# Cross attention: layer norm transposes in the banks of the transposed probabilities, and a new order of projection units

**Trace summary.** How to read it: one execution, slowest core, us unless ns; L and a number is a source line. 1 busy time by engine, 2 the same in 40 slices (tenths; PEclk the granted TensorE clock), 3 DMA queues, 4 the chain that set the end, 5 groups by cost and what they waited for, 6 DMA issues and landing times. The chain is left out here.

```text
span 3516.6 us, 41925 instructions
## 1 busy us (share of the span) xinstructions
PE 3189.1 (91%) x14480; PEld 2523.2 (72%) x14480; DVE 1833.4 (52%) x2848; ACT 1587.1 (45%) x2980; POOL 1329.1 (38%) x1355
## 2 busy tenths in 40 slices
PE   6599997999999968999999999848999799999999
PEld 5477775888888845666766676636777588888887
DVE  4577773333322225777777777747777542222221
ACT  2365553322222224666666666625666342222222
POOL 0344441333333323666656666634444211111110
PEclk8799998999999978999999999978999899999999
DMA  4322213211111122343334333331222230000111
GB/s 141 111 63 72 74 54 122 81 48 48 49 48 48 49 80 80 94 118 103 106 109 114 107 95 107 95 92 54 79 73 63 98 101 32 32 33 32 32 34 36
DMA packets 215045, 264.33 MB, mean 75 GB/s; under 512 B 78459, under 2 KB 100579, under 8 KB 214835
## 3 DMA queue, kind: packets, MB, share of 16 engines
q1 hardware_dynamic: 214835, 261.66, 25.0%
HBM read 125.12 MB, written 60.42 MB: 53 GB/s over the span
## 5 line engine op out<-in xcount | busy, mean ns | idle before, releaser
L1065 DVE TENSOR_REDUCE L1sa_nmax<-L1sa_s 128x2 f32<-128x1024 f32 x256 | 310.6, 1213 | 209.2 <-PE L1sa_s L884 209.2
L1157 POOL TENSOR_TENSOR L1sa_El<-L1sa_E,L1sa_Eh 128x1024 fp32r<-128x1024 f32 x128 | 320.4, 2503 | 148.5 <-ACT L1sa_Eh L972 142.3
L468 DVE TENSOR_TENSOR L1ff_gl<-L1ff_gf,L1ff_gh 128x512 fp32r<-128x512 f32 x128 | 95.4, 745 | 472.9 <-ACT L1ff_gh L428 472.9
L468 DVE TENSOR_TENSOR L0ff_gl<-L0ff_gf,L0ff_gh 128x512 fp32r<-128x512 f32 x128 | 97.5, 762 | 439.1 <-ACT L0ff_gh L428 439.1
L414 ACT ACTIVATE L0ff_gf<-L0ff_f,cols 128x512 f32<-128x512 f32 x128 | 88.3, 690 | 450.1 <-PE L0ff_f L94 450.1
L414 ACT ACTIVATE L1ff_gf<-L1ff_f,cols 128x512 f32<-128x512 f32 x128 | 88.3, 690 | 449.7 <-PE L1ff_f L94 449.7
L981 ACT ACTIVATE L1sa_E<-L1sa_st 128x1024 f32<-128x1024 f32 x256 | 260.3, 1017 | 45.9 <-PE L1sa_st L896 45.9
L92 PE MATMUL L0ff_f<-L0ff_hTh,L0ff_Wh 128*128 128x512 f32 x512 | 203.0, 396 | 5.8 <-POOL L0ff_hTl L235 5.8
L92 PE MATMUL L1ff_f<-L1ff_hTh,L1ff_Wh 128*128 128x512 f32 x512 | 202.9, 396 | 5.7 <-POOL L1ff_hTl L235 5.7
L972 ACT ACTIVATE L1sa_Eh<-L1sa_E 128x1024 fp32r<-128x1024 f32 x192 | 200.6, 1045 | 0.2
L94 PE MATMUL L0ff_f<-L0ff_hTl,L0ff_Wh 128*128 128x512 f32 x512 | 200.2, 391 | 0.0
(11 more groups left out here) (282 smaller groups left out, 8569.6 us busy)
## 6 DMA issues: line engine op xcount, KB each, us to landing
L1sa_OLN<-L1sa_osb SPq DMA_DIRECT2D x128, 192.0 KB, 2.7
L0ff_xs<-x SPq DMA_DIRECT2D x64, 256.0 KB, 2.9
L1sa_stack_q<-L1sa_parts_q SPq DMA_DIRECT2D x128, 128.0 KB, 2.6
L1sa_stack_k<-L1sa_parts_k SPq DMA_DIRECT2D x128, 128.0 KB, 2.6
L1ff_xs<-x SPq DMA_DIRECT2D x64, 256.0 KB, 3.4
L0ca_xs<-in_x SPq DMA_DIRECT2D x32, 256.0 KB, 3.1
L0ca_stage<-in_x SPq DMA_DIRECT2D x32, 256.0 KB, 2.8
x<-L0ca_stage SPq DMA_DIRECT2D x32, 256.0 KB, 2.0
```

The costliest lines, as they stand in the source:

```text
L468: nc.vector.tensor_tensor(gl[:, j % 2, :], gf[:, j % 2, :], f32(gh[:, j % 2, :]), ALU.subtract)\
L1065: nc.vector.reduce_max(nmax[:, h % 2, 2 * (n % 2):2 * (n % 2) + 2], s_bank[:, :, :], AX.X, negate=True)\
L1157: nc.gpsimd.tensor_tensor(El[:, n % 2, :], E[:, n % 3, :], f32(Eh[:, n % 2, :]), ALU.subtract)\
```

**Starting point.**

- median of 3 runs: 3521.89 us
- profiled execution: 3518.35 us, span 3516.6 us
- TensorE busy: 3189.1 us (91%)
- VectorE, ScalarE, GpSimd busy: 1833.4, 1587.1, 1329.1 us
- first cross attention, 116 to 545 us: TensorE busy: 386.13 of 429 us
- one image of it, 252 to 299 us: TensorE, VectorE, ScalarE, GpSimd busy: 43.84, 36.04, 27.54, 20.73 of 47 us

**Reference program.**

```python
def layernorm(x, w, b): ...        # over the last axis, eps 1e-5
# x: (8, 512, 512); ctx: (8, 77, 384); 16 heads of 32
# layer 0
xn, yn = layernorm(x, ln1_w, ln1_b), layernorm(ctx, ln2_w, ln2_b)
q = heads(xn @ Wq); k, v = heads_kv(yn @ Wkv)
p = softmax(q @ k.T * hd ** -0.5)
x = x + merge(p @ v) @ Wproj + bproj
x = x + gelu(layernorm(x, ln3_w, ln3_b) @ W1 + b1) @ W2 + b2
# layer 1
h = layernorm(x, ln1_g, ln1_b)
x = x + mha(h, h, sa_...)           # self attention, 512 keys
h = layernorm(x, ln2_g, ln2_b)
x = x + mha(h, ctx, ca_...)         # cross attention, 77 keys
h = layernorm(x, ln3_g, ln3_b)
x = x + gelu(h @ mlp_w1.T + mlp_b1) @ mlp_w2.T + mlp_b2
```

**Modification.** T leaves the list of units. Its four transposes of the next image are made at the ends of half steps 3 to 6, in the banks `t`, where they take turns with the transposed probabilities in the order of a list, `turns`; each waits until the user two turns before has been read. ScalarE, VectorE and GpSimd handle each transpose in the half step after its own. The units Q and O have a new order (O 0 and 1 before Q 0), spread over the 24 half steps, and GpSimd adds the output's bias in other half steps.

```diff
 CHUNK = (P, P, GL - 2 * P)
 CA_STEPS = G * len(CHUNK)
-CA_ORDER = ([("Q", 0, 3)] + [("T", 1, c) for c in range(KT)]
-            + [("O", -1, 0), ("Q", 1, 0), ("O", -1, 1), ("Q", 1, 1), ("O", -1, 2), ("O", -1, 3), ("Q", 1, 2)])
-CA_FIRST = [("T", 0, c) for c in range(KT)] + [("Q", 0, g) for g in range(3)]
+CA_ORDER = [("Q", 0, 3), ("O", -1, 0), ("O", -1, 1), ("Q", 1, 0), ("O", -1, 2), ("Q", 1, 1), ("O", -1, 3), ("Q", 1, 2)]
+CA_FIRST = [("Q", 0, g) for g in range(3)]
+
+T_HALVES = (3, 4, 5, 6)
 def ca_pieces():
-    quarters = [(*u, c) for u in CA_ORDER for c in range(1 if u[0] == "T" else KT)]
+    quarters = [(*u, c) for u in CA_ORDER for c in range(KT)]
     halves = [[] for _ in range(2 * CA_STEPS)]
     for i, q in enumerate(quarters):
         halves[i * 2 * CA_STEPS // len(quarters)].append(q)
...
         units += [("O", B - 1, t) for t in range(TT)]
         no = {u: i for i, u in enumerate(units)}
+
+        turns = [("T", 0, c) for c in range(KT)]
+        for b in range(B):
+            for half in range(HALVES):
+                if half % 2 == 0:
+                    turns.append(("P", b, half // 2))
+                if half in T_HALVES and exists(b + 1):
+                    turns.append(("T", b + 1, T_HALVES.index(half)))
+        turn = {u: i for i, u in enumerate(turns)}
+
         def tile_at(half):
             t = -(-2 * half // 3)
...
         SUM_BY = ("dve", "dve", "dve", "dve")
         LAST_TILE = (B - 1, 3 * (TILES - LEAD) // 2)
-        STATS, NORMS, BIAS = (13, 14, 15, 16), (19, 20, 21, 22), (1, 8, 13, 17)
+        STATS, NORMS, BIAS = (13, 14, 15, 16), (19, 20, 21, 22), (1, 3, 9, 14)
         def sum_no(b, s):
...
         def _(pe):
             def bank_free(u):
                 kind, b, i = units[u - 2]
-                if kind == "T":
-                    pe.wait_ge(x.e_hf.sem, x.e_hf.at(b, i))
-                elif kind == "Q":
+                if kind == "Q":
                     pe.wait_ge(e_ql.sem, e_ql.at(b, i))
                 else:
                     pe.wait_ge(x.e_res.sem, x.e_res.at(b, i))
+
+            def turn_bank(kind, b, i):
+                at = turn[kind, b, i]
+                if at >= 2:
+                    before, n, j = turns[at - 2]
+                    if before == "T":
+                        pe.wait_ge(x.e_hf.sem, x.e_hf.at(n, j))
+                    else:
+                        pe.wait_ge(e_pl.sem, e_pl.at(n, j))
+                return t_bank[at % 2]
+
+            def T(b, c):
+                if c == 0:
+                    pe.wait_ge(x.e_xn.sem, x.e_xn.at(b, TT - 1))
+                ln_transpose(nc, x, turn_bank("T", b, c), c, cst.ident[:, :]).then_inc(x.e_tr.sem, x.e_tr.unit)
             def piece(kind, b, i, c):
                 u = no[kind, b, i]
                 bank = pj[u % 2]
                 if c == 0 and u >= 2:
                     bank_free(u)
-                if kind == "T":
-                    if i == 0:
-                        pe.wait_ge(x.e_xn.sem, x.e_xn.at(b, TT - 1))
-                    ln_transpose(nc, x, bank, i, cst.ident[:, :]).then_inc(x.e_tr.sem, x.e_tr.unit)
-                elif kind == "Q":
+                if kind == "Q":
                     if i == 0 and c == 0:
                         pe.wait_ge(x.e_hl.sem, x.e_hl.at(b, KT - 1))
                     wh, wl = W["wq"]
...
                 g, c, n = chunk(v)
                 if c == 0:
                     pe.wait_ge(e_pn.sem, e_pn.at(b, g * TT + TT - 1))
-                if b * CA_STEPS + v >= 2:
-                    pe.wait_ge(e_pl.sem, e_pl.no(b * CA_STEPS + v - 2))
+                bank = turn_bank("P", b, v)
                 for qt in range(TT):
-                    last = nc.tensor.transpose(t_bank[v % 2][0:n, qt * P:(qt + 1) * P],
+                    last = nc.tensor.transpose(bank[0:n, qt * P:(qt + 1) * P],
                                                Pr[:, g, qt, c * P:c * P + n], cst.ident[:, :])
                 last.then_inc(e_tp.sem, e_tp.unit)
...
                         PTh[0:n, v % 2, :], PTl[0:n, v % 2, :], c == 0, c == C - 1).then_inc(e_pv.sem, e_pv.unit)
             cst.wait_ident(pe)
+            for c in range(KT):
+                T(0, c)
+            pe.wait_ge(wt.lo.sem, wt.lo.no(WQ - 1))
             for kind, b, i in CA_FIRST:
-                if kind == "Q" and i == 0:
-                    pe.wait_ge(wt.lo.sem, wt.lo.no(WQ - 1))
-                for c in range(1 if kind == "T" else KT):
+                for c in range(KT):
                     piece(kind, b, i, c)
             for s in range(LEAD):
                 scores(0, s)
...
                         PV(b, half // 2 - 1)
                     elif b > 0:
                         PV(b - 1, CA_STEPS - 1)
+                    if half in T_HALVES and exists(b + 1):
+                        T(b + 1, T_HALVES.index(half))
             PV(B - 1, CA_STEPS - 1)
             for t in range(TT):
                 for c in range(KT):
...
                 act.wait_ge(x.e_tr.sem, x.e_tr.at(n, c))
                 if n * KT + c >= 2:
                     act.wait_ge(x.e_hl.sem, x.e_hl.no(n * KT + c - 2))
-                ln_whole(nc, x, pj[no["T", n, c] % 2], c).then_inc(x.e_hf.sem, x.e_hf.unit)
+                ln_whole(nc, x, t_bank[turn["T", n, c] % 2], c).then_inc(x.e_hf.sem, x.e_hf.unit)
             def exp(b, s):
                 g, qt = s // TT, s % TT
...
                     .then_inc(e_oh.sem, e_oh.unit)
             def evacuate(kind, b, i):
-                if kind == "T":
-                    whole(b, i)
-                elif kind == "Q":
+                if kind == "Q":
                     q_hi(b, i)
             def weights_hi(first, end):
...
                         row_sum(B - 1, TILES - 1)
                         normal(B - 1, TILES - 2)
                         normal(B - 1, TILES - 1)
-                    for kind, n, i in evacs[b * HALVES + half]:
-                        if kind == "T":
-                            lo(n, i)
+                    if half - 1 in T_HALVES and exists(b + 1):
+                        lo(b + 1, T_HALVES.index(half - 1))
                     if half in BIAS and b > 0:
                         bias(b - 1, BIAS.index(half))
                     if half == STATS[-1] + 2 and exists(b + 2):
```

More of the change, by code:

```diff
@@ L1740, in p_hi @@
                     act.wait_ge(e_pv.sem, e_pv.no(b * CA_STEPS + v - 2))
-                add_hi(nc, PTh[0:n, v % 2, :], t_bank[v % 2][0:n, :], None).then_inc(e_ph.sem, e_ph.unit)
+                add_hi(nc, PTh[0:n, v % 2, :], t_bank[turn["P", b, v] % 2][0:n, :], None).then_inc(e_ph.sem, e_ph.unit)
             def o_hi(b, g):
@@ L1762, in _ @@
             weights_hi(0, WQ)
+            for c in range(KT):
+                whole(0, c)
             for u in CA_FIRST:
@@ L1776, in _ @@
                         p_hi(b, half // 2)
+                    if half - 1 in T_HALVES and exists(b + 1):
+                        whole(b + 1, T_HALVES.index(half - 1))
                     for u in evacs[b * HALVES + half]:
@@ L1815, in p_lo @@
                 dve.wait_ge(e_ph.sem, e_ph.at(b, v))
-                add_lo(nc, PTl[0:n, v % 2, :], PTh[0:n, v % 2, :], t_bank[v % 2][0:n, :], None)\
+                add_lo(nc, PTl[0:n, v % 2, :], PTh[0:n, v % 2, :], t_bank[turn["P", b, v] % 2][0:n, :], None)\
                     .then_inc(e_pl.sem, e_pl.unit)
@@ L1847, in finish @@
             def finish(kind, b, i):
-                if kind == "T":
-                    hi(b, i)
-                elif kind == "Q":
+                if kind == "Q":
                     q_lo(b, i)
@@ L1867, in _ @@
                 normalise(0, t)
+            for c in range(KT):
+                hi(0, c)
             for u in CA_FIRST:
@@ L1894, in _ @@
                         p_lo(b, half // 2)
+                    if half - 1 in T_HALVES and exists(b + 1):
+                        hi(b + 1, T_HALVES.index(half - 1))
                     for u in evacs[b * HALVES + half]:
```

**Effect.** Change in run time: -1.4%.

The changed kernel takes 3472.32 us (median of 4 runs, 3469.35 to 3478.44) against 3521.83 us before: 49.5 us less, a ratio of 0.9862 with a 95% interval of 0.9845 to 0.9879. The forecast of 3487 us had the right sign, and the lower end of its range was 3476 us. The profiled execution took 3474.51 us.

What follows compares the result with a forecast made beforehand. TensorE was taken to set the pace in the steady part of both cross attentions, with both holes on the path that sets the end. 3521.9 - 43.4 (holes removed) + 8 (new waits) = 3487 us, range 3476 to 3502 us.

Steps and rivals of the forecast that it cites:

- the two waits: Both cross attentions, next image's layer norm transposes: 1.77 and 1.39 us per image, up to 21.5 + 21.9 = 43.4 us removed.
- outcome on the other side: In-order ScalarE and VectorE: queued evacuations cost 3.5 us per image against 3.1 removed, about 3528 us; within 0.2% 0.07, slower 0.03.
- the price of a hole: TensorE in both cross attentions: holes counted at their rows' idle time, up to 43.4 us removed in all.
- 8 us given back: Shared probability-transpose banks: new waits of 0.6 us in each of 14 images, 8 us added back.
- 0.5 us of waiting in each image on the third transpose: Third layer norm transpose waits until probabilities transposed about 2 us earlier have been read twice: 0.5 us.
- 0.1 us on the first output projection: First output projection, now nearer to the end of the previous image's attention, waits about 0.1 us.

**Why the prediction was right in its direction and wrong in its size.**

**Main cause.** In the steady part of both cross attentions TensorE, which sets the pace, lost about 3.65 us in each image at two holes, because four transposes of 0.4 us took turns with long projections in two banks: 1.77 us until VectorE had read a query projection, and 1.39 us until ScalarE had read a transpose. In each stage seven of the eight images transpose the next one's layer norm: six of them have both holes, and the first has one, of 2.6 to 2.7 us. The change closes them. An image of the steady part went from 49.70 to 46.05 us, the two cross attentions from 428.3 and 432.0 to 404.3 and 408.0 us, and the kernel from 3521.8 to 3472.3 us.

**No part that was tried alone, and no pair that was tried, brought the whole gain.** The new order of units, with the bias's new half steps and nothing else, left both holes and took 3526.4 us. The separate banks alone, with the transposes in their old half steps, took 3524.4 us: the fourth then waited 1.89 us for the probabilities that had been transposed just ahead of it. Separate banks and spread transposes with the old order took 3540.0 us, since the next query projection came too early and waited 3.2 us for GpSimd's low part of the last transpose, whereas the same kernel with the new order took 3465.3 us. Order and spread in the old banks took 3499.9 us, with 0.44 and 0.96 us of waiting left. The bias's old half steps in the changed kernel gave 3471.5 us, so they do not matter. That the spread is needed beside the other two parts is read from the 1.89 us of waiting, and not shown by a run: no kernel had the separate banks and the new order without the spread.

**Right: where the time lies, and that nothing else takes it up.** The prediction named the two waits, 43.4 us in both stages, as idle time of the engine that sets the pace. They vanished, and the other engines kept up: VectorE, the next busiest, is busy for 37.1 us of an image of 46.05 us, where it was busy for 38.0 of 49.70. (The stretch of 252 to 299 us in the table of before is 2.7 us short of a whole image.) The outcome on the other side that the prediction named, waits of about 1 us at several turns because the readings queue up, did not come: a steady image has no wait.

**Wrong: the price of a hole.** The prediction's sum took a hole at the idle time that its row shows, 43.4 us for all of them. A hole costs more. In the steady part 3.16 us of idle time cost 3.65 us of an image, a quarter of a microsecond more for each of two waits; in the old banks with the new order and spread, 0.44 + 0.96 = 1.40 us of idle time cost 47.86 - 46.05 = 1.81 us. The rows show how: matmuls overlap. These are the last instructions ahead of each hole before the change:

```profile
252.92 0.30 PE L94 MATMUL L0ca_s<-L0ca_Kb,L0ca_qTh 128*128 128x308 f32 x1
```

```profile
257.80 0.27 PE L1662 MATMUL L0ca_t<-ident,L0ca_Pr 128*52 128x128 f32 x1
```

The transpose behind the first began at 254.99, so 2.07 us lie between two starts that otherwise lie 0.14 apart. The hole costs 1.93 us there and shows as 1.77. The product behind the second began at 259.46, 1.66 us later, where a product elsewhere starts 0.02 us behind the last of four transposes (252.53 and 252.55): 1.64 us, shown as 1.39. Together these are 3.57 of the 3.65 us. The ends of matmuls are modelled in the profile, so the starts are the safer measure. The page "TensorE: Matmul & The Clock Gate" of the Trainium skill, section "Step-by-step: what each phase is for", says: "The 128-cycle drain of one matmul overlaps the 128-cycle fill of the next." The trace agrees that neighbours overlap: matmuls of 0.30 us start 0.14 us apart. By the 128 cycles that this page of the Trainium skill states, at 2.4 GHz, the overlap would be 0.05 us, an estimate; the rows show 0.16 us here, so the price is taken from the rows. With the holes closed, TensorE's busy time fell too, from 46.54 to 46.05 us in a steady image with the same matmuls.

A smaller part is the clock, which the prediction's sum did not have. In the first cross attention busy time fell by 3.6 us (386.13 to 382.55) for the same 1952 matmuls, of which five steady images make about 2.4. In the image ahead of them, where the waits before were longer, the granted clock was 0.89 before (155.44 to 202.06 us) and 0.96 after (160.29 to 202.62 us). What this is worth was not measured apart.

**Wrong: 8 us given back.** The prediction put 0.5 us of waiting in each image on the third transpose, which must wait until the probabilities two turns before have been read twice, and 0.1 us on the first output projection. In a steady image there is neither. Those probabilities are transposed at 296.24 us; ScalarE, behind an exponential, and VectorE read them so, each in order of time:

```profile
296.25 0.97 ACT L1753 ACTIVATE L0ca_Pr<-L0ca_s,L0ca_nmax 128x77 f32<-128x77 f32 x4 [0.16 <-DVE L0ca_nmax L1819]
297.10 0.59 ACT L99 ACTIVATE L0ca_PTh<-L0ca_t 52x512 fp32r<-52x512 f32 x1
```

```profile
297.72 0.68 DVE L105 TENSOR_TENSOR L0ca_PTl<-L0ca_t,L0ca_PTh 52x512 fp32r<-52x512 f32 x1 [0.57 <-ACT L0ca_PTh L99]
```

The second reading ends at 298.40, and the transpose starts at 298.51 us: in time by 0.1 us. The prediction added up the exponential's four pieces of 0.33 us, the copy and the subtraction, 2.6 us, against about 2 us between the two transposes. The pieces overlap and took 0.97 us in all, so the readings ended 2.16 us after the start of the transposes, and the third transpose came 2.27 us after it. The first image of each stage does have short waits of this kind. Taken over both stages, idle time fell by about 40 us, where the forecast had 43.4 less 8, and the time of the stages by 48 us.

**What is left over.** The 48 us of the stages come from one profiled execution of each kernel, and these differ by 43.8 us as a whole (3518.35 and 3474.51), against 49.5 us between the medians. In the same two the self attention between the stages, which no edit touches, took 3.2 us more after the change than before, between the first and the last start of its score matmuls (928.7 and 931.9 us); over all eight kernels it lay between 928.4 and 932.9. So one or two of the 49.5 us are below what the runs can assign.

**What to carry to other kernels.**

When units of different length take turns in two buffers, the reading of a buffer must fit into the one unit between, so short units between long ones can open a hole on both their sides, as they did here. Another pair of buffers helped here when the short units stood far enough from the users two turns on, and when what consumes them stood behind the end of their whole chain: the other banks alone gave nothing, banks and spread with the old order were slower, and all together gave 1.4%. Price a hole by the distance of the starts around it, and not by the idle time of its row, and look at the clock behind it.

**What was not expected of the hardware.**

The granted clock fell behind holes of about 2 to 3 us, inside an otherwise dense stage. With holes of 0.46 and 1.89 us in an image it fell in some images and not in others: 0.66 of full speed in the 5 us behind them, a mean of the levels 1.2 and 2.4 GHz, and an image of 50.62 us instead of 49.08. With one hole of 3.2 us it was 0.71 behind it, and the image took 5 us more than without the hole, of which only 3.2 are idle time. In the kernel before, holes of 1.77 and 1.39 us left the clock at 1.00 in the steady part of the first stage; in the second stage, with 1.83 and about 1.4 us, it fell in one steady image of five (51.3 us at 0.97, instead of 49.8 at 1.00). In the first image of the first stage it fell in a stretch where after the change it did not. That stretch, before and then after:

```profile
190.00:195.00 5.00, 5.00 (x18) 4.23 (x19) 4.61 (x11) 3.09 (x11) 1.64 (x3) 0.69 0.01 3
```

```profile
190.00:195.00 5.00, 5.00 (x28) 4.20 (x27) 4.92 (x13) 2.78 (x11) 2.20 (x3) 1.00 0.01 3
```

The page "TensorE: Matmul & The Clock Gate" of the Trainium skill, section "What's actually happening", says that "the default state is throttled, and activity releases the throttle". The trace of before agrees: in the 22.2 us without a matmul ahead of the first stage the clock stood at 0.50 (100 to 116 us), the lower level, and in the dense part from 202 to 252 us at 1.00. In the two stretches above TensorE started 18 matmuls at 0.69 and 28 at 1.00. The kernel with separate banks alone shows what this does to a comparison: its idle time in an image was 0.8 us below that of the kernel before, and its time the same.
